# A 64 MB adjacency matrix streamed in pieces twice as large, in half as many buffers

### What does this kernel compute?

```python
support = x @ weight
mask = (adj != 0).astype(support.dtype)
rank = jnp.cumsum(mask, axis=1)
deg = rank[:, -1:]
k = jnp.minimum(deg, 100.0)
pos = rank - (deg - k)
w = mask * jnp.where(pos > 0, 0.5 ** (k - pos), 0.0)
out = w @ support + bias
return layernorm(x + out, axis=-1)      # eps 1e-5
```

### What does the change do?

Each full block comes as one piece of 128 x 4096 float32 (2 MB, 16 KB on each partition) into a ring of five buffers, so the ring holds the same 10 MB. The layout on the host drops the splitting into halves, and a block is contiguous in memory as before. VectorE still marks 2048 columns at a time, but both halves wait for the whole 2 MB, and a buffer is free when the second half is marked. The last block alone is loaded as two 1 MB halves, each with a semaphore of its own.

```diff
-    PIECES = FULL * N // PIECE
-    RING = 10
+    RING = 5
...
-        adj_sb = [sb(f"adj_sb{n}", [P, PIECE], fp32) for n in range(RING)]
+        adj_sb = [sb(f"adj_sb{n}", [P, N], fp32) for n in range(RING)]
...
+        end_in = [sem(f"end_in{e}") for e in range(2)]
...
-            for m in range(PIECES):
+            for m in range(FULL):
                 if m >= RING:
-                    sp.wait_ge(marked, CH + m - RING + 1)
-                sp.dma_start(adj_sb[m % RING][:], adj[m]).then_inc(adj_in[m % RING], 16)
+                    sp.wait_ge(marked, CH + 2 * (m - RING + 1))
+                if m < FULL - 1:
+                    sp.dma_start(adj_sb[m % RING][:], adj[m]).then_inc(adj_in[m % RING], 16)
+            for e in range(2):
+                half = slice(e * PIECE, (e + 1) * PIECE)
+                sp.dma_start(adj_sb[(FULL - 1) % RING][:, half], adj[FULL - 1, :, half]).then_inc(end_in[e], 16)
...
             def mark(n):
-                m = n - 2
-                dve.wait_ge(adj_in[m % RING], 16 * (m // RING + 1))
+                m, e = n // 2 - 1, n % 2
+                if m < FULL - 1:
+                    dve.wait_ge(adj_in[m % RING], 16 * (m // RING + 1))
+                else:
+                    dve.wait_ge(end_in[e], 16)
                 if n >= MRING:
                     dve.wait_ge(counted, 2 * (n - MRING + 1))
-                v.tensor_scalar(marks[n % MRING][:], adj_sb[m % RING][:], 0.0, None, ALU.not_equal).then_inc(marked, 1)
+                v.tensor_scalar(marks[n % MRING][:], adj_sb[m % RING][:, e * PIECE:(e + 1) * PIECE], 0.0, None,
+                                ALU.not_equal).then_inc(marked, 1)
...
-    main = main.reshape(blocks, 128, 2, n // 2).transpose(0, 2, 1, 3)[::-1].reshape(blocks * 2, 128, n // 2)
+    main = main[::-1]
```

### What does the profiler show before the change?

The page is one execution under the profiler, slowest core; times in us unless marked ns, Lnnn a source line. Parts: engine busy times, 40 slices in busy tenths (PEclk is TensorE's granted clock), DMA queues, the critical chain, the costliest instruction groups (busy, mean ns, idle before and its releaser), DMA issues.

```text
span 190.9 us, 3774 instructions
## 1 busy us (share of the span) xinstructions
PE 169.7 (89%) x1398; PEld 82.2 (43%) x1398; DVE 142.4 (75%) x239; ACT 152.6 (80%) x148; POOL 8.8 (5%) x26
## 2 busy tenths in 40 slices
PE   7498999999999999999999999999999999999700
PEld 2484664444444444444253544435554444445400
DVE  4597989998998887767777777858777777771452
ACT  3059999888888889888597896959999899889810
POOL 6000000000000000000000000000000000000091
PEclk9789999999999999999999999999999999999985
DMA  5899999999999999999999999999999999920015
GB/s 178 304 431 424 427 414 427 419 417 424 412 424 422 421 421 422 417 421 417 424 424 417 421 422 417 426 421 417 419 421 417 424 422 419 405 89 0 0 32 187
DMA packets 11042, 70.00 MB, mean 367 GB/s; under 512 B 1426, under 2 KB 2450, under 8 KB 2834
## 3 DMA queue, kind: packets, MB, share of 16 engines
q1 hardware_dynamic: 10736, 69.74, 88.8%
q10 hardware_dynamic: 290, 0.03, 0.1%
HBM read 68.72 MB, written 1.05 MB: 365 GB/s over the span
## 4 chain that ended last, share of the span: by engine, by line
DMA 66%; PE 19%; DVE 7%; issue 2%; ACT 2%; POOL 2%; POOLq 2%; DVEq 0%
DMA adj_sb<-in_adj_dram 63%; PE sums L241 9%; PE bits L227 6%; DVE marks L341 4%; DMA w_sb<-in_L_gnn_weight_dram 3%; PE sums L210 3%; POOL rstd L194 2%; POOLq L58 2%; PE sums L204 1%; DVE rest L360 1%; DVE parts L358 1%; ACT weights L301 1%; ACT sq L322 1%; DVE marks L347 0%; ACT support L292 0%
## 5 line engine op out<-in xcount | busy, mean ns | idle before, releaser
L301 ACT ACTIVATE weights<-bits,start 128x1024 int16<-128x1024 f32 x128 | 139.6, 1114 | 18.5 <-PE bits L227 18.5
L241 PE MATMUL sums<-weights,parts 128*64 128x512 bf16 x792 | 107.6, 379 | 0.0
L341 DVE TENSOR_SCALAR marks<-adj_sb 128x2048 bf16<-128x2048 f32 x64 | 78.2, 1224 | 24.3 <-DMA adj_sb<-in_adj_dram 22.6
L227 PE MATMUL bits<-marks,rule 128*64 128x512 bf16 x528 | 80.4, 383 | 6.5 <-DVE marks L347 1.4
L241 PEld LDWEIGHTS sums<-weights,parts 128*64 128x64 bf16 x792 | 45.9, 110 | 39.6 <-ACT weights L301 0.4
L347 DVE TENSOR_SCALAR marks<-weights 1x1024 int16<-1x1024 int16 x128 | 48.6, 409 | 7.0 <-ACT weights L301 6.9
L227 PEld LDWEIGHTS bits<-marks,rule 128*64 128x64 bf16 x528 | 26.8, 109 | 48.7 <-DVE marks L347 28.0
L194 POOL TENSOR_TENSOR rstd<-var,mhalf 128x16 f32<-128x16 f32 x2 | 5.8, 2915 | 177.0 <-DVE var L398 177.0
L292 ACT ACTIVATE support<-sums,scale 128x512 f32<-128x512 f32 x4 | 2.8, 688 | 7.0 <-PE sums L204 7.0
L204 PE MATMUL sums<-w_c,xT_sb 128*128 128x128 f32 x32 | 5.7, 349 | 2.6 <-DVE w_c L372 2.6
L210 PE MATMUL sums<-xT_sb,centre 64*64 64x512 f32 x16 | 7.6, 1039 | 0.0
(11 more groups left out here) (41 smaller groups left out, 20.2 us busy)
## 6 DMA issues: line engine op xcount, KB each, us to landing
adj_sb<-in_adj_dram SPq DMA_DIRECT2D x64, 1024.0 KB, 23.7
out_dram<-y SPq DMA_DIRECT2D x4, 256.0 KB, 2.3
xT_sb<-in_xT_dram SPq DMA_DIRECT2D x1, 571.5 KB, 6.7
last_sb<-in_adj_last_dram SPq DMA_DIRECT2D x1, 512.0 KB, 5.0
xT_sb<-in_xT_dram SPq DMA_DIRECT2D x1, 461.0 KB, 3.8
w_sb<-in_L_gnn_weight_dram ACTq DMA_DIRECT2D x1, 32.0 KB
bias_sb<-in_L_gnn_bias_dram ACTq DMA_DIRECT2D x2, 0.2 KB, 7.6
```

The lines of the kernel that those rows point to most:

```text
L227: last = mm(bits[rows, s % 2, lo:lo + H], rule[:, rows], marks[s // 2 % MRING][:, m:m + H], start=True, stop=True)
L241: last = mm(sums[h * D:(h + 1) * D, c], parts[:, k, u, a], w[:, h * H:(h + 1) * H], start=(b == NB - 1 and a == 0), stop=(b == 0 and a == ...
L301: nc.scalar.activation(weights[s % WRING][:], bits[:, s % 2, :], ACT.Relu, bias=b0[:, 0:1]).then_inc(weighed, 1)
L341: v.tensor_scalar(marks[n % MRING][:], adj_sb[m % RING][:], 0.0, None, ALU.not_equal).then_inc(marked, 1)
```

### How long did it take before?

| what | value |
|---|---|
| time, median of 3 runs | 193.11 us (192.85 to 193.19) |
| the profiled execution: its time, and its span in the trace | 192.8 us, 190.9 us |
| busy: TensorE, VectorE, ScalarE | 169.7, 142.4, 152.6 us |
| queue of the loads and stores (q1): 69.74 MB, share of 16 DMA engines' span | 88.8% |
| chain that ended last: share of loads of `adj` | 63% |
| piece of 1 MB, median from issue to landing | 23.7 us |
| granted TensorE clock, mean | 0.975 |

### What was expected?

The stream of the matrix was taken to bound the kernel. From 193.1 us, 0.5 us came off for longer rows and 1.6 us was added for the end, giving 194.2 us, range 191.5 to 195.2.

### Faster or slower?

New time over old: 0.995, so faster.

The changed kernel took 191.84 us (median of 6, 191.73 to 192.98) against 193.07 us before (6 runs beside it, 192.85 to 193.19). The ratio is 0.995, with a 95% interval of 0.9925 to 0.9974: faster by about half a per cent, where slower was forecast.

A forecast was written before the change was run, and what follows sets the result against it.

The forecast's parts named there:

- the gain of longer rows: In the matrix stream: 16 KB rows instead of 8 KB were counted as saving 0.5 us.
- the early window: Near the start of the matrix stream: 428 GB/s with 8 KB rows, so row length alone does not explain the difference.
- The bound that the forecast itself had named for the gain: In the matrix stream: halving rows or pieces may win back 428 GB/s, 1.9% of about 160 us, or 3 us.
- Its sum for the other side: Whole kernel: longer rows stream at about 428 GB/s, 3 us less, end's 1.6 us given back, 191.7 us; faster had 0.36.
- The cost of the end: After the last block but one lands: ten steps left at 1.09 us each, end bound by steps, loses about 1.6 us.
- the later first landing: At the start: the first piece lands about 1 us later, which is absorbed behind the stream.

### Why was the prediction wrong?

The forecast was 194.2 us, slower; the kernel took 191.84 us against 193.07 us before, faster. In twelve more executions it took 192.25 us against 193.06, a ratio of 0.9975 with an interval that ends at 1.0001, so the forecast had the wrong sign, while the size of the gain is not fixed closely. The main cause is the rate of the stream: with rows of 16 KB instead of 8 KB the matrix moved at 426 GB/s instead of 420 over a 60 us window, and the block ahead of the last, the last one that is loaded whole, was complete some 2 to 2.5 us earlier (163.13 and 162.77 us in two executions, against 165.26 us before). The larger pieces, which leave more steps of work behind the last whole block, gave back about 1.4 us of it.

**The step that failed: the gain of longer rows was counted as 0.5 us, and it was 2.2 us.** With pieces of 2 MB and as many issues and completions as in the changed kernel, but rows of 8 KB, the kernel took 194.49 us, against 192.25 us for the changed kernel beside it. The stream of that run was at 420 GB/s, as before the change. So it is the row length that counts, and not the number of issues. The forecast had read the early window from 12 to 20 us as evidence against this: it showed 428 GB/s with rows of 8 KB. But 8 us at the start are not the rate of the stream; in the run with 8 KB rows the same early window showed 428 again, and the stream after it 420, and over five traces with 16 KB rows that window spread from 426 to 435 GB/s. The bound that the forecast itself had named for the gain, 3 us, was nearly right, and was set aside on that window. Its sum for the other side, 191.7 us for a stream at some 428 GB/s, had the right mechanism; that it meets the first median within 0.2 us is in part luck, as the twelve later executions had theirs at 192.25 us.

Where the gain comes from can be put in numbers. The load queue carried 10,240 packets with 8 KB rows and 6,272 with 16 KB rows, 3,968 fewer, or 248 for each of the 16 DMA engines if they share evenly. The last whole block was marked at 165.49 us and at 162.77 us, 2.7 us apart; that is about 11 ns for each packet saved. The Trainium skill, in "DMA: Bandwidth & Descriptors", section "Why small descriptors are slow (HBM only)", gives each packet a fixed overhead on the DMA engine's internal bus. The measurement agrees in kind, with a cost for each packet that is found at 8 KB too; whether it is this overhead, no run here shows. The same page's "Rules for kernel authors" asks for 128 partitions and at least 1 MiB per DMA for the highest bandwidth. The kernel before fulfilled that at 420 GB/s, so here the rule did not yet give the highest rate.

**The cost of the end was forecast as 1.6 us, and that was right.** The forecast said that the first half of the last whole block has to wait for its second half, and that ten steps of about 1.09 us are then left. In the trace ScalarE ran ten steps in 10.82 us without a gap after that landing. The larger pieces alone, with rows of 8 KB, cost 1.4 us (194.49 against 193.06), and there the last step was counted at 176.83 us, where the forecast had 176.7. In the traces the end came 25.6 us after this block was complete before the change (190.9 - 165.26), and 27.2 us with it (190.0 - 162.77): 1.6 us more. Loading the last four blocks in halves, beside the earlier load of the weights, brought the distance back to 25.7 us, and its median was 1.1 us lower than with the earlier load of the weights alone (191.38 against 192.47).

**The sum with the measured terms:** 193.1 - 2.2 + 1.4 = 192.3 us. Both terms are differences to the run with 8 KB rows, so this sum closes by itself; with the first six runs of the changed kernel, 191.84 us, the gain of the rows would be 2.6 us, and the runs do not fix it more closely. One trace of each kernel splits the same way: the last whole block 2.5 us earlier (165.26 to 162.77 us), the distance from there to the end 1.6 us longer, and so the span 0.9 us shorter (190.9 to 190.0 us).

**That the later first landing is absorbed, was right; that the start is safe, was not considered.** Where the weights came early, VectorE marked the first piece at 14.09 us, after a wait of 1.03 us for it, and still waited for 21 landings in all, so the stream and not the first piece set the pace. In one execution of the changed kernel the 32 KB of weights, which ride on ScalarE's queue beside the stream, were there at 17.73 us instead of the 6.68 us before. TensorE then had no gap to the end, and the execution took 192.98 us; in another the weights were there at 6.64 us and it took 191.71 us. With the weights put behind three pieces of the matrix, there at 22.45 us, the kernel took 196.98 us. So late weights are harmless as long as TensorE catches up with the stream, and cost nearly one us for each us after that (between these two traces, weights 4.7 us later and a span of 195.4 us instead of 191.3). The changed kernel's 18 executions spread from 191.71 to 193.99 us, those of before beside them from 192.7 to 193.49 us. With the weights ahead of the matrix, none of seven was above 192.74 us, which fits; but the median, 192.47 us, was no lower, so late weights are not what sets the usual time. The landing of the weights is known for two of the 18 executions only, so that the others near 193 to 194 us had late weights is inferred, not shown. TensorE's mean granted clock (a share of the full 2.4 GHz), which is known for all 18, points that way. In the execution with the weights at 17.73 us it was at its lower level (0.50, 1.2 GHz) from 12 to 20 us, after TensorE had waited idle. The mean was 0.943 there, and 0.930 to 0.936 in the four with the weights put behind three pieces. It was 0.933 to 0.944 in nine of the 18, among them all five of 192.98 us and more, but three of the nine took only 191.7 to 192.1 us, so it does not give the time by itself.

Why the weights come late in some executions stays open. The granted clock was at least 0.950 in all 29 executions with 8 KB rows for which it is known, with the weights on ScalarE's queue as well, so these low clocks were seen only with 16 KB rows. The Trainium skill, in "DMA: Bandwidth & Descriptors", section "Queues, rings and completion order", says that each DMA engine takes turns between its queues at the boundaries of packets. Longer rows would then make each turn of the weights' queue wait longer; no run here shows these turns.

### What carries over to other kernels?

Where a stream keeps the DMA engines busy all the time, the length of the contiguous row is worth trying before the number of transfers: it has to be priced over the long window, not over the first microseconds. Make the pieces small again for the last blocks, and count the steps that are left when the last large piece lands, at the pace of the slowest engine. Look in more than one execution at when the small loads land that the first computation needs. Put ahead of the stream in the same queue, they kept the times together here (none of seven above 192.74 us), but did not lower the median.

### What did the runs show of the hardware?

- A row of 8 KB was not long enough for the highest rate seen here: 420 GB/s with 8 KB rows in both the 1 MB and the 2 MB pieces, 426 to 427 GB/s with 16 KB rows where the long window was undisturbed, at a DMA share of 1.00 to 1.01 in all of them.
- Halving the number of issues and completions at the same row length changed nothing that shows in the rate: 420 GB/s in both cases.
- A load of 32 KB on a second queue, beside a saturated stream of 16 KB rows, was there at 6.64 us in one execution and at 17.73 us in another of the same kernel.
